# A fifth buffer of probabilities in the attention stage, sets of keys weighed in eight visits instead of six, and a new placement of maxima and of the last ffn's pieces

### What is the reference?

```python
# x: 16 sequences x 1024 positions x 256, float32
x = x + mamba(layernorm(x), ...)
x = x + ffn(layernorm(x), weight, bias)      # both operands quantised to fp6 in blocks of 32
x = x + attention(layernorm(x), ...)         # below
x = x + ffn(layernorm(x), weight, bias)

def attention(x, W_attn, b_attn, W_proj, b_proj):   # 16 heads of 16
    q, k, v = split_heads(x @ W_attn + b_attn)
    att = einsum('bhqd,bhkd->bhqk', q, k) / sqrt(16)
    att = softmax(where(causal, att, -inf))
    y = einsum('bhqk,bhkd->bhqd', att, v)
    return merge_heads(y) @ W_proj + b_proj
```

### What was edited?

The ring of probabilities gets a fifth set, and its index counts on over the sequences (48 sets in each, which 5 doesn't divide). Per group of heads there were six visits of two sets each; now there are eight, of 2, 2, 1, 1, 2, 1, 1 and 2 sets. The items of maxima, the reads of heads, and the pieces of projection and last ffn get other places. No operation is added or dropped.

```diff
-PROBS = 4
+PROBS = 5
-ITEM_AT = (-50, -50, -50, -48, -47, -47, -45, -44, -44, -42, -41, -40, -39, -38, -37, -37, -36, -36, -34, -33, -33,
-           -31, -30, -28, -28, -26, -26, -26, -24, -23, -22, -22, -21, -18, -18, -17, -14, -14)
+ITEM_AT = (-53, -51, -50, -49, -47, -47, -46, -45, -43, -42, -41, -40, -40, -40, -38, -37, -35, -34, -34, -32, -32,
+           -30, -29, -29, -28, -27, -27, -25, -24, -23, -22, -21, -20, -20, -18, -17, -17, -16)
-WEIGH_AT = (11, 11, 16, 16, 22, 22, 28, 28, 38, 38, 43, 43)
+WEIGH_AT = (10, 10, 16, 16, 21, 26, 29, 29, 36, 37, 43, 43)
-READ_HEADS_AT = (16, 42)
+READ_HEADS_AT = (16, 45)
-TILE_AT = (9, 13, 18, 24)
+TILE_AT = (8, 12, 17, 22)
-TURN3_AT = ((1, 0), (1, 5), (1, 34), (2, 1))
-FFN3_AT = ((2, 29), (2, 33), (3, 1), (3, 5))
+TURN3_AT = ((1, 0), (1, 5), (1, 34), (2, 2))
+FFN3_AT = ((2, 29), (2, 34), (3, 1), (3, 4))
-APPLY3_AT = ((0, 8), (0, 10), (0, 11), (0, 13), (0, 16), (0, 24), (0, 33), (0, 37))
-QUANT3_AT = (((0, 19), (0, 21), (0, 26), (0, 36)), ((1, 4), (1, 10), (1, 17), (1, 18)))
+APPLY3_AT = ((0, 8), (0, 9), (0, 15), (0, 16), (0, 31), (0, 34), (0, 36), (1, 3))
+QUANT3_AT = (((0, 20), (0, 23), (0, 28), (0, 35)), ((1, 5), (1, 8), (1, 20), (1, 28)))
...
-    v_sb[:, par, kb, g * GH + j, :], prob[:, y % PROBS, j, 0:SET_W[i]],
+    v_sb[:, par, kb, g * GH + j, :], prob[:, (s * NG * NSET + y) % PROBS, j, 0:SET_W[i]],
```

More of the change, by code:

```diff
@@ L1435, in exp @@
                             act.wait_ge(sem["weighted"], at("weighted", s, y - PROBS + 1))
-                        nc.scalar.activation(prob[:, y % PROBS, j * PACK[i]:(j + 1) * PACK[i], 0:w],
+                        nc.scalar.activation(prob[:, (s * NG * NSET + y) % PROBS, j * PACK[i]:(j + 1) * PACK[i], 0:w],
                                              ps[:, E_BANK[x % 3], 0:PACK[i] * w].rearrange("p (h q) -> p h q", q=w),
@@ L1519, in causal @@
                         pool.sem_inc(set_whole, 1)
-                        nc.gpsimd.affine_select(out=prob[:, y % PROBS, :, 0:P], in_=prob[:, y % PROBS, :, 0:P],
+                        nc.gpsimd.affine_select(out=prob[:, (s * NG * NSET + y) % PROBS, :, 0:P], in_=prob[:, (s * NG * NSET + y) % PROBS, :, 0:P],
                                                 compare_op=ALU.is_ge, fill=0.0, base=0, pattern=[[0, GH], [1, P]],
```

### What did one profiled run look like?

How to read it: one execution, slowest core, us unless ns; L and a number is a source line. 1 busy time by engine, 2 the same in 40 slices (tenths; PEclk the granted TensorE clock), 3 DMA queues, 4 the chain that set the end, 5 groups by cost and what they waited for, 6 DMA issues and landing times.

```text
span 3710.7 us, 61783 instructions
## 1 busy us (share of the span) xinstructions
PE 3473.4 (94%) x21447; PEld 1904.5 (51%) x21704; DVE 3202.4 (86%) x5936; ACT 2378.8 (64%) x4226; POOL 517.1 (14%) x652
## 2 busy tenths in 40 slices
PE   6999999999999996799999999999999999999997
PEld 3555555555555554344455455455445545545544
DVE  6899999999999987688988988988988898898895
ACT  5566666666666663276666766766666666676674
POOL 0000000000000000112222212221221222221123
PEclk8999999999999998799999999999999999999999
DMA  2122222222222212644444434443344344443311
GB/s 82 40 81 92 88 88 80 88 80 80 83 80 80 80 69 80 122 70 77 75 75 76 71 68 71 76 85 55 70 87 75 59 76 75 76 76 73 61 30 46
DMA packets 160087, 278.15 MB, mean 75 GB/s; under 512 B 26928, under 2 KB 77360, under 8 KB 151664
## 3 DMA queue, kind: packets, MB, share of 16 engines
q1 hardware_dynamic: 159856, 275.08, 32.6%
HBM read 172.24 MB, written 101.71 MB: 74 GB/s over the span
## 4 chain that ended last, share of the span: by engine, by line
PE 42%; DVE 12%; ACT 3%; issue 2%; POOL 0%; DMA 0%; SPq 0%; another core or an unknown queue 0%; DVEq 0%; POOLq 0%; ACTq 0%
PE ps L1252 12%; PE ps L1213 11%; PE ps L1235 9%; DVE m_part L1557 8%; PE ps L1278 3%; PE ps L1295 3%; PE ps L1217 2%; ACT prob L1436 2%; ACT xn_c L1454 1%; PE ps L1261 1%; PE ps L1286 1%; DVE xn_c L283 1%; DVE xq_c L278 0%; DVE qs_c L269 0%; PE ps L1269 0%
## 5 line engine op out<-in xcount | busy, mean ns | idle before, releaser
L1436 ACT ACTIVATE prob<-ps 128x512 f32<-128x512 f32 (+1 forms) x2432 | 1270.7, 581 | 668.3 <-PE ps L1235 503.1
L1557 DVE TENSOR_REDUCE m_part<-ps 128x1 f32<-128x512 f32 (+3 forms) x2432 | 1445.1, 653 | 236.6 <-PE ps L1217 129.5
L1213 PE MATMUL ps<-k_stack,q_stack 96*128 96x512 bf16 (+3 forms) x3072 | 852.2, 332 | 66.6 <-DVE m_part L1557 34.6
L1235 PE MATMUL ps<-q_stack,k_stack 128*128 128x512 bf16 x2815 | 729.8, 321 | 7.4 <-ACT prob L1436 1.1
L1252 PE MATMUL ps<-prob,v_sb 128*17 128x512 f32 (+3 forms) x6144 | 570.3, 489 | 22.8 <-issue 4.3
L1520 POOL TENSOR_SCALAR_AFFINE_SELECT prob<-prob 128x512 f32<-128x512 f32 x512 | 333.3, 663 | 1624.2 <-ACT prob L1436 1624.2
L533 PE MATMUL ps<-xt,w_in_sb 128*128 128x512 f32 x1024 | 465.3, 602 | 29.7 <-ACT xc_pad L766 24.7
L1213 PEld LDWEIGHTS ps<-k_stack,q_stack 96*128 96x128 bf16 x3072 | 288.8, 98 | 385.0 <-DVE m_part L1557 233.2
L1235 PEld LDWEIGHTS ps<-q_stack,k_stack 128*128 128x128 bf16 x3072 | 268.4, 97 | 251.4 <-ACT prob L1436 77.7
L1217 PE MATMUL ps<-mask_qk,ident_h 128*128 128x128 bf16 x2048 | 396.5, 222 | 0.0
L533 PEld LDWEIGHTS ps<-xt,w_in_sb 128*128 128x128 f32 x1024 | 190.5, 192 | 263.4 <-issue 208.0
(11 more groups left out here) (139 smaller groups left out, 4261.0 us busy)
## 6 DMA issues: line engine op xcount, KB each, us to landing
parts_dram<-part SPq DMA_DIRECT2D x192, 256.0 KB, 2.1
q_stack<-parts_dram SPq DMA_DIRECT2D x384, 128.0 KB, 4.5
k_stack<-parts_dram SPq DMA_DIRECT2D x384, 128.0 KB, 6.9
v_dram<-v_aug SPq DMA_DIRECT2D x16, 1088.0 KB, 4.2
v_sb<-v_dram SPq DMA_DIRECT2D x16, 1088.0 KB, 6.1
x_ahead<-in_L_attn_a_x SPq DMA_DIRECT2D x16, 1024.0 KB, 6.3
x_res<-in_L_attn_a_x SPq DMA_DIRECT2D x16, 1024.0 KB, 7.5
mid_dram<-x_mid SPq DMA_DIRECT2D x16, 1024.0 KB, 5.0
```

Source lines behind the costliest of these rows:

```text
L1213: last = nc.tensor.matmul(out_cols, q_stack[0:STACK, h, qt * P:(qt + 1) * P], k_stack[0:STACK, h, seg * BANK:seg * BANK + w], start=True, ...
L1235: last = nc.tensor.matmul(ps[:, E_BANK[x % 3], m * w:(m + 1) * w], k_stack[:, h, kb * P:(kb + 1) * P], q_stack[:, h, q0:q0 + w], start=Tru ...
L1436: nc.scalar.activation(prob[:, y % PROBS, j * PACK[i]:(j + 1) * PACK[i], 0:w], ps[:, E_BANK[x % 3], 0:PACK[i] * w].rearrange("p (h q) -> p ...
L1557: nc.vector.tensor_reduce(m_part[:, seg, j:j + heads, qt], src, axis=AX.X, op=ALU.max, negate=True).then_inc(sem["max_read"], 1)
```

### How fast was the old version?

| | |
|---|---|
| median of 3 runs | 3718.07 us |
| the profiled execution | 3712.89 us, its span 3710.7 us |
| TensorE matmuls busy | 3473.4 us (94%) |
| VectorE busy | 3202.4 us (86%) |
| ScalarE busy | 2378.8 us (64%) |
| GpSimd busy | 517.1 us (14%) |
| row maxima, VectorE, line 1557 | 2432 reductions, 1445.1 us |
| exponentials, ScalarE, line 1436 | 2432, 1270.7 us |
| weighing, TensorE, line 1252 | 6144 records, 570.3 us |

### What was expected?

The prediction took TensorE to set the pace where the change acts. From 3718 us it added 29 for visits and took off 40 for waits and 2 for the fifth buffer: 3705 us, range 3665 to 3745.

### Did it help?

The kernel needs nearly the same time, 0.16% less.

The changed kernel takes 3712.01 us (median of 20 runs) and the kernel before 3718.12 us in the same rounds (20 runs): ratio 0.9984, 95% interval 0.9977 to 0.9991. That is 6 us less, 0.16%.

A forecast was written before the change was run, and what follows sets the result against it.

The forecast's parts named there:

- What bounds the kernel: Where the change acts, TensorE sets the pace: busy 386.7 of 400 us, against VectorE 347.1 and ScalarE 269.3.
- The price of visits, 29 us: On TensorE, 128 more visits to the weighing, each losing 0.2 to 0.25 us, add about 29 us.
- The waits given back, 40 us: On TensorE, less waiting of maxima items for VectorE's reads was expected to give 40 us back.
- the loss behind VectorE's reads: TensorE's true loss from maxima items waiting for VectorE's reads, put between 35 and 100 us over the stage.
- 67 us of shown idle: TensorE's 13.3 us idle in 400, some 67 over the stage: nearly all better placement can return, plus modelled matmul ends.
- The reason given for it: For the 40 us: new maxima items stand less bunched, and shorter weighing blocks starve VectorE less.
- The second half: Part of the reason for the 40 us, not sized separately: shorter weighing blocks starve VectorE less.
- The fifth buffer of probabilities, 2 us: It removes ScalarE's waits for a weighing, 53.0 us in 63 waits, but ScalarE has slack; 2 us gained.
- The strongest way to the other side, 3737 us with waits that only move: VectorE's waits move to other units, giving back 10 us against 29 for visits: 3737 us; slower by over 0.2%: 0.33.
- its largest chance: For the whole kernel's time, 0.47 was given to being faster by over 0.2%.

### Why was the prediction mostly right, and where it missed?

**The main cause.** TensorE works through one fixed list, and in it the change pays 28 us for more visits (each time TensorE goes over from scores to multiplying the probabilities with v, and back) and takes 33 us of TensorE's waits away, most of them for VectorE's reads of the PSUM banks in which TensorE computes row maxima. The difference of 5 us is near the 6 us measured (3718.12 to 3712.01 us, ratio 0.9984). Both numbers are estimates from the traces: a visit loses 0.09 us going in and 0.13 going out, 128 are added, and the period of a sequence fell from 133.63 to 133.31 us in spite of 1.76 us of visits more, so 2.1 us of waits per sequence went, times 16. Read from the distances between matmuls, TensorE's waits fell by about the same, from 6.9 to 4.9 us per sequence. The waits went because weighing, maxima and the last ffn's pieces were placed to fit each other. No part that was tried does it alone: put on the kernel before, the new weighing alone took 3804.5 us and the new maxima alone 3856.6 us; with the old weighing and four buffers under all the new places it took 3789.4 us, and with the old places of the ffn's pieces in the changed kernel 3779.8 us.

**What bounds the kernel: right.** The prediction said that TensorE sets the pace. Every run's time follows TensorE's time per sequence, from 133.31 us with a run of 3712 to 143.29 us with one of 3857.

**The price of visits, 29 us: right.** The traces give 28 us. That a visit was read at 0.2 to 0.25 us from one pair in the trace was enough, since its two gaps are nearly the same everywhere. The change from bf16 to float32 is not what costs them: float32 transposes over the whole array follow a score after 0.21 us, as another score does.

**The waits given back, 40 us: right in direction, too large in size.** It was 33 us. This term explains most of why 3705 us was forecast and 3712 measured. The prediction put the loss behind VectorE's reads between 35 and 100 us; it was 4.6 us per sequence, some 74 us, and 29 us of it came back. The 40 was a choice that no row fixed, and that it came so near is in part luck. The prediction had also counted 67 us of shown idle over the stage as nearly all that can be given back. Part of that idle was no idle: 257 matmul records are missing from the trace before (21447 matmuls beside 21704 weight loads). A trace of the changed kernel with four buffers, which lacks 256, shows 2.7 us more idle per 400 us than the whole trace with five, and both have the same period; so some 14 of the 67 us were missing records.

**The reason given for it: wrong in its first half.** The prediction put the gain down to maxima that stand less bunched and to shorter blocks of weighing. The less bunched maxima alone cost 141 us. What matters is how a bunch stands to a visit: with a visit just ahead of three maxima they followed at 0.22 us in all 36 groups that were read, with none ahead at up to 0.60 us, VectorE's pace. The second half is borne out in part: with six visits instead of eight, at nearly the same units, the kernel took 3734.4 us, 22 more, although it saves 28 us of visits, so the two splits were worth about 50 us in this schedule. Whether by the shorter blocks or by a visit standing at one more unit is not separated; two thirds of the waits that came back stood around or behind the unit whose visit was gone. Merging one of the pairs that had been split, at units 36 and 37, brought no time back (3717.8 us, ratio 0.9998): 14 us of visits went, and new waits came in their place.

**The fifth buffer of probabilities, 2 us: nothing.** With four buffers the changed kernel took 3711.6 us (ratio 0.9987, beside 0.9984 with five). ScalarE's 53.0 us of waits for a weighing did vanish, but they were off the path, and it was the new units of the visits that removed them, as they are gone with four buffers too.

**The strongest way to the other side, 3737 us with waits that only move: did not come**, though it is what four of the partial changes did, and more strongly: 62 to 141 us slower than before. The prediction had nothing of that coupling. That the whole came out ahead depended on all parts fitting, which the trace before could not show. Nor did the outcome fall where the prediction put its largest chance: it gave 0.47 to a gain of over 0.2% and 0.2 to a change within 0.2%, and 0.16% is the latter.

### What carries over to other kernels?

When one engine runs a fixed list and another empties its buffers more slowly than it fills them, work that needs no buffer is filler: put it right ahead of a bunch, and split it where it lasts longer than the slower engine needs, even if each split costs a little. Judge such a schedule as a whole: a place that is good in one list can cost 2 to 4% in another, so neither an ablation nor a part carried over says what that part is worth in the full change. Measure by the period of the repeating unit and by distances between starts, and compare the counts of matmuls and weight loads before trusting idle time.

### What had not been expected of the hardware

The schedule repeats to within a few hundredths of a microsecond: the stretches between transposes of maxima are 33.41 or 33.42, 32.51 or 32.52, 30.77 or 30.78 and 36.91 us in nearly every sequence of the stage before. A difference of 0.3 us in a period of 133 is therefore read from one trace, except where the schedule itself does not settle (with the old weighing under the new places, sequences of 137.6 and 139.3 us take turns), while the times of whole runs scatter by 8 us (3706.57 to 3714.67). And moving the items of maxima by at most three units each, with no work added, cost 3.9% of the whole kernel.
